# Causal attention: row maxima from three of six bf16 part products, two tiles at once in the array's halves

**Profile.** One profiled execution on the slowest core, in us unless ns is written; L12 is line 12 of the kernel. 1 busy time (PEld: TensorE's weight loads), 2 busy tenths in 40 slices (PEclk: granted clock), 3 DMA queues, 4 the chain that ended last, 5 costly groups with the idle time before them and its releaser, 6 DMA issues. The chain is left out here.

```text
span 6529.1 us, 101602 instructions
## 1 busy us (share of the span) xinstructions
PE 5865.2 (90%) x29700; PEld 2741.1 (42%) x29700; DVE 4215.3 (65%) x6934; ACT 2697.6 (41%) x5424; POOL 1252.0 (19%) x681
## 2 busy tenths in 40 slices
PE   7699999999997886999999999979897989678889
PEld 3223333333333552233333333336554555466655
DVE  5688787877862236887878878622345632798832
ACT  1046666666673221566666666732221111000011
POOL 1598700000000112000000000001131100577710
PEclk9789999999998997899999999989998999777799
DMA  6412200000002123000000000021101110000011
GB/s 182 123 57 79 67 19 30 17 30 21 27 4 89 55 83 122 23 23 29 18 30 17 30 24 24 4 82 50 48 10 54 39 47 29 27 20 19 20 37 32
DMA packets 216345, 283.99 MB, mean 43 GB/s; under 512 B 17186, under 2 KB 188196, under 8 KB 207140
## 3 DMA queue, kind: packets, MB, share of 16 engines
q1 hardware_dynamic: 198180, 246.14, 12.1%
q0 software_dynamic: 4064, 25.18, 1.1%
q10 hardware_dynamic: 13600, 6.56, 0.3%
HBM read 183.19 MB, written 94.11 MB: 42 GB/s over the span
## 5 line engine op out<-in xcount | busy, mean ns | idle before, releaser
L351 DVE TENSOR_REDUCE a_piece_max<-a_first_ps 128x1 f32<-128x512 f32 (+3 forms) x4608 | 2676.2, 640 | 643.5 <-PE a_first_ps L244 397.5
L323 ACT ACTIVATE a_exps<-a_second_ps 128x512 f32<-128x512 f32 (+3 forms) x4608 | 2243.0, 566 | 1306.1 <-PE a_second_ps L257 809.1
L241 PE MATMUL a_first_ps<-a_k_rows,a_q_rows 96*128 96x512 bf16 (+3 forms) x4608 | 1730.7, 379 | 129.9 <-DMA a_v_cols<-v_cols 98.3
L257 PE MATMUL a_second_ps<-a_q_rows,a_k_rows 98*128 98x512 bf16 (+3 forms) x4608 | 1557.6, 365 | 41.1 <-ACT a_exps L323 27.5
L270 PE MATMUL a_acc_ps<-a_exps,a_v_cols 128*32 128x512 f32 (+3 forms) x9216 | 1213.6, 572 | 0.0
L241 PEld LDWEIGHTS a_first_ps<-a_k_rows,a_q_rows 96*128 96x128 bf16 x4608 | 449.7, 98 | 1410.7 <-DVE a_piece_max L351 1060.4
L257 PEld LDWEIGHTS a_second_ps<-a_q_rows,a_k_rows 98*128 98x128 bf16 x4608 | 444.5, 98 | 589.0 <-ACT a_exps L323 332.0
L888 POOL MEMSET m_spread<- 16x256 f32 x2 | 0.6, 302 | 3038.0 <-POOLq L1960 3038.0
L1034 PE MATMUL f_up_ps<-f_xt,f_wi 128*128 128x512 f32 x896 | 406.7, 597 | 9.8 <-DMA f_bias_out<-in_L_ffn_down_bias_dram 9.8
L1045 PE MATMUL f_y_ps<-f_wd,f_act_t 128*128 128x256 f32 x1792 | 392.1, 379 | 0.0
L1045 PEld LDWEIGHTS f_y_ps<-f_wd,f_act_t 128*128 128x128 f32 x1792 | 338.3, 190 | 46.5 <-issue 1.9
(11 more groups left out here) (216 smaller groups left out, 5322.0 us busy)
## 6 DMA issues: line engine op xcount, KB each, us to landing
v_cols<-p_v_tiles SPq DMA_DIRECT2D x16, 1024.0 KB, 7.1
a_v_cols<-v_cols SPq DMA_DIRECT2D x32, 512.0 KB
f_raw<-x SPq DMA_DIRECT2D x32, 512.0 KB, 4.5
q_parts<-p_parts SPq DMA_DIRECT2D x32, 384.0 KB, 2.7
k_parts<-p_parts SPq DMA_DIRECT2D x32, 384.0 KB, 2.8
a_q_rows<-q_parts SPq DMA_DIRECT2D x32, 384.0 KB
a_k_rows<-k_parts SPq DMA_DIRECT2D x32, 384.0 KB
x<-f_y SPq DMA_DIRECT2D x24, 512.0 KB, 3.2
```

What stands on the lines that cost most here:

```text
L241: done = pe.matmul(first_ps[:, j % FS, 0:width], q_rows[0:ROWS, h.slot, qt * P:(qt + 1) * P], k_rows[0:ROWS, h.slot, k0:k0 + width], start ...
L257: done = pe.matmul(second_ps[:, slot, start:BANK], k_rows[0:ROWS + 2, h.slot, kt * P:(kt + 1) * P], q_rows[0:ROWS + 2, h.slot, q0 + start: ...
L323: nc.scalar.activation(exps[:, t % NE, start:BANK], second_ps[:, t % NS, start:BANK], ACT.Exp, scale=HD ** -0.5).then_inc(exp_ready, 1)
L351: nc.vector.reduce_max(piece_max[:, qt, piece:piece + 1], first_ps[:, j % FS, 0:width], AX.X).then_inc(first_read, 1)
```

**Old kernel.**

| | us |
|---|---|
| median of three runs | 6534.62 (6534.36 to 6534.98) |
| span of the profiled execution | 6529.1 |
| PE busy | 5865.2 (90%) |
| DVE busy | 4215.3 (65%) |
| ACT busy | 2697.6 (41%) |
| DVE row maxima (L351), 4608 | 2676.2, mean 640 ns |
| PE first pass (L241), 4608 | 1730.7, mean 379 ns; idle before 129.9, of it 98.3 for the load of v |
| PE second pass (L257), 4608 | 1557.6, mean 365 ns |
| PE products with v (L270), 9216 | 1213.6, mean 572 ns |

**Reference program.**

```python
Q, K, V = (to_heads(Q), to_heads(K), to_heads(V))      # 16 heads, d_k = 16, S = 4096
scores = jnp.einsum('bhqd,bhkd->bhqk', Q, K) / jnp.sqrt(jnp.float32(d_k))
scores = jnp.where(causal, scores, -jnp.inf)
attn = jax.nn.softmax(scores, axis=-1)
out = jnp.einsum('bhqk,bhkd->bhqd', attn, V)
```

**Patch.** The first pass takes only the products high x high, middle x high and high x middle of the parts, 48 rows of contraction in place of 96. The tiles go in pairs: the even one in array rows 0 to 47, the odd one in rows 64 to 111, from copies `q_upper` and `k_upper` that are loaded besides. TensorE issues a pair when both its banks have been read, and the masks of diagonal tiles after both matmuls; VectorE waits once for both tiles. Pairs are due at two points of a round, after two tiles of scores each, and are done at 92% of the rounds. The load of a head has 13 transfers for 7, and the rows of the six products, which the second pass still uses whole, stand in another order. ScalarE copies finished sums out after the third exponential of a round and no longer after the fourth. The banks stay at three, three and two.

```diff
-    work = [sum(job[2] for job in jobs[:j + 1]) for j in range(len(jobs))]
-    job_end = [sum(w <= work[-1] * min(1.0, (g + 1) / R / 0.88) for w in work) for g in range(R)]
+    work = [sum(job[2] for job in jobs[:2 * j + 2]) for j in range(PAIRED)]
+    pair_end = [sum(w <= work[-1] * min(1.0, (g + 1) / (2 * R) / 0.92) for w in work) for g in range(2 * R)]
     FS, NS, NE = 3, 3, 8
...
-    LOADED = 7 * DMA
+    READS = 2
+    LOADED = 13 * DMA
...
+        q_upper = sb("q_upper", [P, 3, S], BF16)
+        k_upper = sb("k_upper", [P, 3, S], BF16)
...
+                sp.dma_start(qu[64:64 + 2 * HD], q_parts[n][0:2]).then_inc(full, DMA)
+                sp.dma_start(ku[64:64 + 2 * HD], k_parts[n][0].partition_broadcast(2)).then_inc(full, DMA)
+                sp.dma_start(qu[64 + 2 * HD:64 + 3 * HD], q_parts[n][0]).then_inc(full, DMA)
+                sp.dma_start(ku[64 + 2 * HD:64 + 3 * HD], k_parts[n][1]).then_inc(full, DMA)
...
-            def first_job(h, j):
-
-                qt, k0, width, diagonal, _ = jobs[j]
-                pe.wait_ge(first_read, h.past(J, max(0, j - FS + 1)))
-                done = pe.matmul(first_ps[:, j % FS, 0:width], q_rows[0:ROWS, h.slot, qt * P:(qt + 1) * P],
-                                 k_rows[0:ROWS, h.slot, k0:k0 + width], start=True, stop=diagonal is None)
-                if diagonal is not None:
-                    done = pe.matmul(first_ps[:, j % FS, diagonal:diagonal + P], ident_bf[:, :], mask_first[:, :],
-                                     start=False, stop=True)
-                done.then_inc(first_ready, 1)
+            def first_pair(h, i):
+
+                pe.wait_ge(first_read, h.past(J, max(0, 2 * i + 1 - FS + 1)))
+                for upper in range(2):
+                    j = 2 * i + upper
+                    qt, k0, width, diagonal, _ = jobs[j]
+                    q, k, row = ((q_rows, k_rows, 0), (q_upper, k_upper, 64))[upper]
+                    done = pe.matmul(first_ps[:, j % FS, 0:width], q[row:row + 3 * HD, h.slot, qt * P:(qt + 1) * P],
+                                     k[row:row + 3 * HD, h.slot, k0:k0 + width], start=True, stop=diagonal is None)
+                    if diagonal is None:
+                        done.then_inc(first_ready, 1)
+                for j in (2 * i, 2 * i + 1):
+                    diagonal = jobs[j][3]
+                    if diagonal is not None:
+                        pe.matmul(first_ps[:, j % FS, diagonal:diagonal + P], ident_bf[:, :], mask_first[:, :],
+                                  start=False, stop=True).then_inc(first_ready, 1)
...
-                    for i in range(4):
-                        j = job_if_due(n, j, j < job_end[g])
-                        if i == 2:
-                            times_v(h, g)
-                            j = job_if_due(n, j, j < job_end[g])
-                        if g + 1 < R or not last:
-                            scores(m, t0 + i)
-                    while j < job_end[g]:
-                        j = job_if_due(n, j, True)
+                    for half in range(2):
+                        if g + 1 < R or not last:
+                            scores(m, t0 + 2 * half)
+                            scores(m, t0 + 2 * half + 1)
+                        if i < PAIRED:
+                            i = pairs_due(n, i, pair_end[2 * g + half])
+                        if half == 0:
+                            times_v(h, g)
...
                 for j, (qt, _, width, _, piece) in enumerate(jobs):
-                    dve.wait_ge(first_ready, h.at(J, j + 1))
+                    if j % 2 == 0:
+                        dve.wait_ge(first_ready, h.at(J, j + 2))
```

More of the change, by code:

```diff
@@ L132, in attention @@
     J = len(jobs) + 1
+    PAIRED = len(jobs) // 2
     R, T = len(rounds), 4 * len(rounds)
-    work = [sum(job[2] for job in jobs[:j + 1]) for j in range(len(jobs))]
-    job_end = [sum(w <= work[-1] * min(1.0, (g + 1) / R / 0.88) for w in work) for g in range(R)]
+    work = [sum(job[2] for job in jobs[:2 * j + 2]) for j in range(PAIRED)]
+    pair_end = [sum(w <= work[-1] * min(1.0, (g + 1) / (2 * R) / 0.92) for w in work) for g in range(2 * R)]
     FS, NS, NE = 3, 3, 8
     COPIES = (max(i for i, tiles in enumerate(rounds) if any(t[1] < 4 for t in tiles)), R - 1)
-    LOADED = 7 * DMA
+    READS = 2
+    LOADED = 13 * DMA
     with ExitStack() as ctx:
@@ L181, in load @@
                 q, k, n, full = q_rows[:, h.slot, :], k_rows[:, h.slot, :], h.index, loaded[h.slot]
[L182 to L185, removed]
+                qu, ku = q_upper[:, h.slot, :], k_upper[:, h.slot, :]
+                sp.dma_start(q[0:2 * HD], q_parts[n][0:2]).then_inc(full, DMA)
+                sp.dma_start(k[0:2 * HD], k_parts[n][0].partition_broadcast(2)).then_inc(full, DMA)
+                sp.dma_start(q[2 * HD:3 * HD], q_parts[n][0]).then_inc(full, DMA)
+                sp.dma_start(k[2 * HD:4 * HD], k_parts[n][1].partition_broadcast(2)).then_inc(full, DMA)
+                sp.dma_start(qu[64:64 + 2 * HD], q_parts[n][0:2]).then_inc(full, DMA)
+                sp.dma_start(ku[64:64 + 2 * HD], k_parts[n][0].partition_broadcast(2)).then_inc(full, DMA)
+                sp.dma_start(qu[64 + 2 * HD:64 + 3 * HD], q_parts[n][0]).then_inc(full, DMA)
+                sp.dma_start(ku[64 + 2 * HD:64 + 3 * HD], k_parts[n][1]).then_inc(full, DMA)
+                sp.dma_start(q[3 * HD:5 * HD], q_parts[n][1:3]).then_inc(full, DMA)
                 sp.dma_start(q[5 * HD:6 * HD], q_parts[n][0]).then_inc(full, DMA)
+                sp.dma_start(k[4 * HD:5 * HD], k_parts[n][0]).then_inc(full, DMA)
                 sp.dma_start(k[5 * HD:6 * HD], k_parts[n][2]).then_inc(full, DMA)
@@ L196, in store_out @@
             def store_out(h, s):
-                sp.wait_ge(acc_read, h.at(2, s + 3))
+                sp.wait_ge(acc_read, h.at(READS, s + 3))
                 for c in range(4):
@@ L267, in times_v @@
                     if kt == 0 and c in (0, S // BANK - 1):
-                        pe.wait_ge(acc_read, h.at(2, 1 + c // 4))
+                        pe.wait_ge(acc_read, h.at(READS, 1 + c // 4))
                     pe.wait_ge(exp_ready, h.at(T, NS + 4 * g + p + 1))
@@ L278, in start_second, with pairs_due @@
                     scores(h, t)
[L280 to L284, removed]
+            def pairs_due(h, i, due):
+                for n in range(i, due):
+                    first_pair(h, n)
+                return max(i, due)
             def step(h, last):
-                n, j = h.next(1), len(jobs) + 1 if last else 0
+                n, i = h.next(1), PAIRED + 1 if last else 0
                 if not last:
@@ L291, in step @@
                 for g in range(R):
-                    if j == len(jobs):
+                    if i == PAIRED:
                         turn_maxima(n)
-                        j += 1
+                        i += 1
                     if g + 1 == R and not last:
@@ L297, in step @@
                     m, t0 = (h, 4 * g + 4) if g + 1 < R else (n, 0)
-                    for i in range(4):
-                        j = job_if_due(n, j, j < job_end[g])
-                        if i == 2:
-                            times_v(h, g)
-                            j = job_if_due(n, j, j < job_end[g])
-                        if g + 1 < R or not last:
-                            scores(m, t0 + i)
-                    while j < job_end[g]:
-                        j = job_if_due(n, j, True)
+                    for half in range(2):
[5 more added lines that the diff above has]
+                        if half == 0:
+                            times_v(h, g)
             first = Head(0, 0)
             pe.wait_ge(loaded[0], LOADED)
-            for j in range(len(jobs)):
-                first_job(first, j)
+            pairs_due(first, 0, PAIRED)
             turn_maxima(first)
@@ L318, in _, with exponentials @@
         def _(act):
-            def exponentials(h, g):
+            def exponentials(h, g, copies=nothing):
                 for t, (_, _, start, _) in enumerate(rounds[g], 4 * g):
@@ L324, in exponentials @@
                                          ACT.Exp, scale=HD ** -0.5).then_inc(exp_ready, 1)
+                    if t % 4 == 2:
+                        copies()
             def step(h, last):
@@ L328, in step @@
                     if g + 1 < R:
-                        exponentials(h, g + 1)
+                        exponentials(h, g + 1, lambda: copy_out(h, g))
                     elif not last:
-                        exponentials(h.next(1), 0)
-                    if g in COPIES:
+                        exponentials(h.next(1), 0, lambda: copy_out(h, g))
+                    else:
                         copy_out(h, g)
             def copy_out(h, g):
[L336 to L339, removed]
+                if g in COPIES:
+                    i = COPIES.index(g)
+                    act.wait_ge(out_stored[i], h.past(4 * DMA, 0))
```

(2 more changed lines are left out.)

**After the run.** Slower: a run takes 10.0% more time than it did.

The changed kernel takes 7188.41 us (median of 4 runs, 7184.8 to 7191.34) against 6534.49 us: ratio 1.100, 95% interval 1.0985 to 1.1016, 654 us slower. The direction was forecast, the size was not: the forecast was 6,750 us, 6,580 to 6,930.

What follows compares the result with a forecast made beforehand. A tight loop between TensorE and VectorE was taken to bound the attention stages. Heads going from 104.3 to 111 us (30 x 6.5 = +200 us) and perhaps 20 us of loads gave 6,750 us, range 6,580 to 6,930.

Steps and rivals of the forecast that it cites:

- The main cause: First pass beside the second: coarser handing over with the same three banks lengthens a round from 2.84 to 3.1 us.
- The ordinary round: Attention round of four reductions: 1.9 us to the next pair plus 1.2 us to the one after, 3.1 us.
- Halving the array's work gains TensorE nothing: First pass on TensorE: 0.4 us a round saved, four more turns of about 0.1 us each, almost nothing net.
- the sum for a head: Heads running both passes: 83.6 / 0.82 = 102 us, tail 8, border 1, 111 us; thirty heads add 200 us.
- tail: End of a head, its first pass over: VectorE idle about 12 us before the change, 8 us after it.
- border: Border of a head: 1 us added to its time.
- The loads: Two bare waits for loads, 98 us before: half again as many q and k bytes add perhaps 20 us.
- The other side: Attention heads: VectorE never starves, a head falls to 91 us, kernel near 6,140 us; chance of faster 0.2.

**Why the prediction had the direction and missed the size.**

**The main cause was named and is shown.** The change hands two tiles over as one unit: TensorE starts a pair only when both its banks are free, and VectorE starts only when both tiles are done. A ring of three banks holds one such unit and a half, so the next pair must wait until the first tile of the last has been reduced. Two runs show it, each by one step. With both tiles on the whole array and the order of the matmuls kept, waiting for each tile by itself took the kernel from 7351.0 to 6811.1 us, 540 us. With the change as it is and a fourth bank for the first pass (the bank taken from the sums of the second pass), it went from 7188.4 to 6736.9 us, 452 us of the 654 that were lost.

**The ordinary round was nearly right.** The prediction made it 3.1 us from two stretches: 1.9 us from the pair ahead of the products with v to the next, and 1.2 us from that one to the pair after. The trace has 1.85 and 1.21 us, a round of 3.06, where the kernel before had 2.84 us. But this is the shorter of two kinds. Where a tile of the round lies on the diagonal, its mask is one more matmul ahead of the products with v and the round takes 3.2 us; and some rounds hold three pairs. Rounds of VectorE in one head (start, busy time, count; in brackets the idle time):

```profile
1109.65 3.70 DVE L368 TENSOR_REDUCE a_piece_max<-a_first_ps 128x1 f32<-128x512 f32 x6 [0.57 <-PE a_first_ps L253]
1113.91 2.63 DVE L368 TENSOR_REDUCE a_piece_max<-a_first_ps 128x1 f32<-128x512 f32 x4 [0.57 <-PE a_first_ps L253]
1117.14 2.49 DVE L368 TENSOR_REDUCE a_piece_max<-a_first_ps 128x1 f32<-128x512 f32 x4 [0.60 <-PE a_first_ps L253]
```

The first of these rounds has three pairs and takes 4.26 us, the second has a mask and takes 3.23.

**Halving the array's work gains TensorE nothing, as said, but for one thing.** A pair takes 0.39 us from start to end and 0.32 us until the next work may load its weights (1008.29 to 1008.61), and it begins about 0.09 us after the last column of the score ahead (1009.61 + 2 x 0.22 = 1010.05, then 1010.14). That is 0.41 us for a pair, and two matmuls on the whole array take 0.44. The Trainium skill, "TensorEngine Tiling (Array Packing)", section Tiling Modes, says that changing the mode drains the array. The trace agrees in so far as about 0.1 us goes on either side; whether that is the draining or the weight load, which here no longer starts ahead of its matmul, it does not tell apart. What was not foreseen is that both tiles come out sooner: with halves VectorE starts 0.46 us after the pair's first matmul, on the whole array 0.63 us, and in a loop that waits for itself this counts in full. Pairs on the whole array took 7351.0 us, 163 us more than with halves.

**The step that failed is the sum for a head: "VectorE works 82% of it: 83.6 / 0.82 = 102 us, plus a tail of 8 us and 1 us at the border, 111 us".** The share of an ordinary round was taken for the whole head. A head took 123.6 us; thirty heads at 12.6 us more than forecast are 378 of the 438 us by which the kernel missed the forecast of 6,750 us. For the head from 1020.15 to 1142.30 us:

| stretch of the head, us | predicted | measured |
|---|---|---|
| from the turning of the maxima to the first reduction (tail, border) | 9 | 7.9 |
| from there to the next turning | 102, VectorE busy 82% | 114.2, VectorE busy 75% |

The first row and the second, taken apart into its opening and the rest (columns: length, busy PE, PEld, DVE, ACT, POOL with counts, granted clock, DMA share, GB/s):

```profile
1020.15:1028.07 7.92, 5.68 (x41) 2.09 (x45) 0.56 (x3) 3.93 (x11) 0.00 (x0) 0.73 0.03 6
1028.07:1045.00 16.93, 14.95 (x78) 3.45 (x78) 9.60 (x19) 7.29 (x16) 0.00 (x0) 0.82 0.19 62
1045.00:1142.30 97.30, 86.00 (x528) 22.35 (x526) 75.93 (x127) 60.09 (x122) 0.00 (x0) 1.00 0.08 23
```

In the opening VectorE works 57%, in the rest, with its masked rounds, 78%. At 82% the two would have taken 11.7 and 92.6 us: each lost about 5 us, and the remaining 2 us are VectorE's own work, 85.5 us where 83.6 were reckoned.

The tail came as forecast, but by luck. The prediction cut it from 12 us to 8 because of the goal of 92%, and the 12 us were misread: the 24.2 us of idle time in the kernel before lie ahead of the first reductions of three heads, not of two. These are the first two; the third waited 6.91 us as well:

```profile
1001.34 0.29 DVE L351 TENSOR_REDUCE a_piece_max<-a_first_ps 128x1 f32<-128x128 f32 x1 [10.43 <-PE a_first_ps L244]
1105.16 0.82 DVE L351 TENSOR_REDUCE a_piece_max<-a_first_ps 128x1 f32<-128x128 f32 x2 [6.91 <-PE a_first_ps L244]
```

From the turning to the first reduction it is 8.9 us before and 8.7 after, in the mean of thirty heads; the tail did not shrink.

**Left out: a stop at the opening, and the clock after it.** With less second-pass work left to cover the storing of the maxima, TensorE stands still for them: 72.4 us in 30 heads, 1.2 us in the kernel before. In this head it stood 2.24 us, until 1023.81, and from there the granted clock was 0.50, the 1.2 GHz level. These are that stretch, the opening of a head in the kernel before, and two heads of the changed kernel whole:

```profile
1023.80:1028.00 4.20, 4.19 (x24) 1.30 (x26) 0.00 (x0) 2.97 (x7) 0.00 (x0) 0.50 0.03 6
```

```profile
1097.30:1122.15 24.85, 24.34 (x181) 9.35 (x179) 15.26 (x30) 17.85 (x41) 0.00 (x0) 1.00 0.23 61
```

```profile
1762.90:1882.40 119.50, 103.65 (x641) 27.65 (x641) 86.11 (x147) 71.07 (x146) 0.00 (x0) 0.99 0.09 28
1268.40:1392.40 124.00, 109.05 (x641) 28.19 (x641) 86.11 (x147) 71.45 (x146) 0.00 (x0) 0.93 0.08 27
```

Before, 20 of the thirty heads ran at the full clock throughout, and VectorE works 15.3 of such a head's first 24.85 us, against 10.2 in the head above. Over thirty heads TensorE was at the lower level for about 400 us, before for 64. The two whole heads have the same work, and 3.4 and 17.1 us at the lower level; the second is 4.5 us longer, a third of the 13.7 us that differ. At that price the 340 us more would be some 110 us of the 654. That is an estimate; no run separates it. The clock is not the main cause: with pairs on the whole array TensorE was at the lower level for 250 us of the thirty heads, less than with halves, and the kernel was 163 us slower; with waits tile by tile it was 210 us, 40 us less, and the kernel was 540 us faster.

**Left out as well: the first pass that runs alone.** The prediction counted thirty heads that run beside another and took the first head of each attention as unchanged. There the granted clock is 0.50, the 1.2 GHz level, before as after, and nothing but the pairs' own loop sets the pace: 107.1 us for 81.0, twice, 52 us. With pairs on the whole array it is 128.2 us, with waits tile by tile 81.0, with four banks 81.9.

**The loads were right.** The two bare waits for the longer loads were estimated at 20 us more, measured 118.3 - 98.3 = 20 us.

**The other side did not come.** It had VectorE never starving and the kernel near 6,140 us. Even with four banks a head takes (2027.1 - 374.5) / 15 = 110 us: order, loads and the 92% cost their share too. With single tiles of all six products between the scores, and of the change only its loads, the order of rows, the 92% and the earlier copies, the kernel took 6620.4 us, 91 us above the one before; its waits for the stored shift, 64 us, and the longer first loads, 19 us, are nearly as much; two tiles in a row, each waited for by itself, cost 191 us more.

**What to carry to other kernels.**

Count a ring in units of what is handed over at once: as soon as two tiles share one wait, three banks are one and a half units, and producer and consumer begin to take turns; price it as the loop from a unit's start to the release of its first bank. Before pairing work to save time on an engine, ask whether the pair can be handed over tile by tile, and whether there are banks for two pairs. Price a change in every stretch where the work runs: the stretches in which it runs alone, the opening of a head, the rounds with a mask. One round's share is not the head's. And do not credit a shorter tail unless the trace says what the tail is waiting for.

**What the runs showed of the hardware.**

- Two matmuls in the upper and the lower half of the array start together (1007.08 both) and take 0.39 us each, as long as one alone: they do run at the same time, and the next work loads its weights 0.32 us after them, where two on the whole array take 0.44 us. The price is about 0.1 us before and after.
- The Trainium skill, "TensorEngine Tiling (Array Packing)", section PSUM Bottleneck, warns that tiling speeds up TensorE and not the emptying of PSUM. In the first pass that runs alone the emptying was the pace already, VectorE busy 64.97 of 65 us: reducing 512 columns takes 0.69 us by itself with or without halves, and the array's shorter work could only shorten the wait in the loop.
- In the first pass alone the granted clock is 0.50, the 1.2 GHz level, also in the kernel before, where the matmuls' rows cover 62.67 of 65 us while VectorE, busy 64.97, sets the pace: covered time is no sign of the full clock.
- After a stop of 2.24 us for the stored maxima TensorE's granted clock was 0.50 for the next 4.2 us. In the kernel before, without that stop, 20 of thirty heads kept 1.00 throughout.
